# Criss-cross attention over eight images: where the row exponentials are loaded, multiplied and transposed

## The chip, the cores and the metric

The kernel runs on one core of a Trainium2 chip. The metric is the device time of one execution in microseconds. PE is the matrix engine, PEld its weight loads, DVE the vector engine, ACT the scalar engine, POOL the GpSimd engine, and SP the engine that here only issues transfers; "SPq" is SP's instruction queue.

## The reference, cut to what matters

For each of 8 images x of 512 channels and 96 rows by 96 columns, 1x1 convolutions give q, k (64 channels) and v (512 channels). Each pixel attends to the pixels of its row and of its column; one softmax spans both:

```
e_row = einsum('ncyx,ncyi->niyx', q, k)
e_col = einsum('ncyx,ncix->niyx', q, k)      # own pixel masked with -1e30
attn  = softmax(concatenate([e_row, e_col], axis=1), axis=1)
a_row, a_col = attn[:, :96], attn[:, 96:]
out = einsum('niyx,ncyi->ncyx', a_row, v) + einsum('niyx,ncix->ncyx', a_col, v)
return gamma * out + x
```

## The kernel before

**Stages.** The work is a software pipeline over images. In the *main stage* of image m the projections of its 24 blocks of 4 rows (384 pixels) run on PE (L827 for q and k, L836 for v), mixed with the averages (L873) of the image before. For each block ACT also takes the exponentials of the row energies (L480) into a two-slot staging tile `row_st`, and SP stores them to HBM (`row_exp_dram`, 144 KB a block, L280). Between two main stages lies the *weights stage* (the functions called `weights`, one per engine), in which all five engines work on one image:

1. Column energies (L899, L903) and their exponentials, 24 blocks, into `col_exp`, which is the upper 96 partitions of the output tile `kept`. A short chain on DVE (L729 to L758) then gives `row_factor` and `col_factor`, the softmax factors, in slot 3 of the tile `res`.
2. *Column weights*, 24 blocks of 96 x 384: POOL multiplies a block of `col_exp` by its factors in place (L404); PE transposes it (four transposes, L921) into one of four PSUM banks; ACT takes its high half as fp16 (L543), DVE the low half (L766).
3. *Row weights*, 24 blocks again: SP loads a block of row exponentials from HBM (L341) into one of the two slots of `row_st`; POOL multiplies it into one of two `row_weight` tiles, which are slots 0 and 1 of `res` (L415); PE transposes it (L937); ACT takes the high half (L549), DVE the low half (L778).

In the trace L404 and L415 are the POOL products of steps 2 and 3.

**Order and waits around the change.** Every engine runs its program in order, and semaphores tie them. On SP the weights stage is: loads of row blocks 0 and 1, a wait for the stores of v, a wait for the last column energies, four loads of v for the main stage (L288), then loads 2 to 23. Load i waits until POOL has multiplied block i-2 (L340), since that frees its slot. On POOL all 24 products of step 2 come first; the product of row block i then waits for its load and, from block 2 on, for PE to have transposed block i-2. PE takes row block i once it is multiplied and once the low half of block i-4 is taken (four banks). ACT's row exponentials of the next image (L476) wait until the staging slots are free of the loads.

Three instructions of the next image fall into steps 2 and 3, and only when there is a next image (seven times of eight): DVE reduces its second block (L612, between blocks 8 and 9 of step 2), ACT splits off the high half of its first block before step 3 (L460), and DVE takes the low half of that block after block 4 of step 3 (L630, `split_lo`: `xl` from the two SBUF tiles `x_ring` and `xh`). PE begins the main stage with L827 right behind its last row transpose. In the main stage POOL only adds the residual (L426) to finished blocks.

Of the kernel before, what the change touches and what calls it, by code (L numbers as in the profile page):

```python
# [16 lines left out]
S = 96  # L17
CH = C // P
L = 4
# [13 lines left out]
RR = 4  # L33
COL_SLOTS = 2
ROW_SLOTS = 4
STEPS = 2 * NB
PER_IMAGE = CH * STEPS
SEED = 1
# [29 lines left out]
def criss_cross(nc, x, wqkT, bqk, wvT, bv, gamma, out):  # L68
    ctx = ExitStack()
    with ctx:  # L70
# [66 lines left out]

        col_exp = kept[0:S, :]
        kept_by_col = kept[:, :].rearrange("p (y x) -> p x y", x=S)
        row_weight = [res[0:S, i, :] for i in range(2)]  # L140
        g_row = res[0:1, 2, 0:S].rearrange("p (b l) -> p b l", l=L)
        row_factor, col_factor = res[0:S, 3, 0:S], res[0:S, 3, S:2 * S]
        joint, col_sumT = res[0:S, 3, 2 * S:3 * S], res[0:S, 3, 3 * S:4 * S]
# [72 lines left out]
        s_cwT = sem("col_weight_transposed")  # L216
        s_cwhi = sem("colw_hi_ready")
        s_cwlo = sem("colw_lo_ready")
        s_rin = [sem(f"row_exp_loaded{i}") for i in range(2)]
        s_rw = sem("row_weight_ready")  # L220
        s_rwT = sem("row_weight_transposed")
        s_rwhi = sem("roww_hi_ready")
# [37 lines left out]
        @block.sync  # L260
        def _(sp):
            wv_in = x_ring[:, :, :].rearrange("p s n -> p (s n)")[:, 0:CH * C].rearrange("p (c n) -> p c n", c=CH)
            wqk_in = x_ring[:, :, :].rearrange("p s n -> p (s n)")[:, CH * C:CH * C + CH * P]\
                .rearrange("p (c n) -> p c n", c=CH)
            sp.dma_start(gamma_sb[:, :], gamma).then_inc(s_const, 16)
            sp.dma_start(wv_in, wvT.rearrange("(c p) n -> p c n", p=P)).then_inc(s_const, 16)
            sp.dma_start(wqk_in, wqkT.rearrange("(c p) n -> p c n", p=P)).then_inc(s_const, 16)
            sp.dma_start(bqk_sb[:, :], bqk).then_inc(s_const, 16)
            sp.dma_start(bv_sb[:, :], bv).then_inc(s_const, 16)
            for s in s_ost:  # L270
                sp.sem_inc(s, 16 * SEED)

            def store_v(m, b, j):
                sp.wait_ge(s_vlo, m * (NB * GR) + (b * GR + j + 1))
                sp.dma_start(v_dram[m, :, b * BL + j * P:b * BL + (j + 1) * P, :].rearrange("g p e -> p g e"),
                             v_st[:, j, :, :, :].rearrange("p g h c -> p g (h c)")).then_inc(s_vst[j], 16)

            def store_row_exp(m, b):
                sp.wait_ge(s_rexp, m * NB + (b + 1))
                sp.dma_start(row_exp_dram[m, :, b, :], row_st[:, b % 2, :]).then_inc(s_rst[b % 2], 16)  # L280

            def load_v(k, g, row, j):

                first = g == 0 and not row and j < VR
                if not first:
                    sp.wait_ge(s_bmm, step_at(k, g, row, j) + (SEED - VR + 1))
                lines = (v_rows if row else v_cols)[k, g, :, j * L:(j + 1) * L, :]
                sp.dma_start(v_slot[j % VR][:, :, :, :].rearrange("p l h c -> p l (h c)"), lines)\  # L288
                    .then_inc(s_vin[j % VR], 16)

            def load_res(k, g, j):
                if g == 0 and j < RR:
                    sp.wait_ge(s_rwT, k * NB + NB)
                    alone(sp)
                else:
                    sp.wait_ge(s_out, k * (CH * NB) + (SEED + g * NB + j - RR + 1))
                sp.dma_start(res[:, j % RR, :], x_chunk[k, g, j]).then_inc(s_resin[j % RR], 16)

            def store_out(k, g, j):
                sp.wait_ge(s_out, k * (CH * NB) + (SEED + g * NB + j + 1))  # L300
                sp.dma_start(out_chunk[k, g, j], kept[:, j * BL:(j + 1) * BL]).then_inc(s_ost[j % RR], 16)  # L301

            def step(k, g, row, j):
                if j + VR < NB:
                    load_v(k, g, row, j + VR)
                elif not row:
                    load_v(k, g, True, j + VR - NB)
                elif g + 1 < CH:
                    load_v(k, g + 1, False, j + VR - NB)
                if row:  # L310
                    if j >= 2:
                        store_out(k, g, j - 2)
                    if j + 2 < NB:
                        load_res(k, g, j + 2)
                    if j == NB - 1:
                        store_out(k, g, j - 1)
                        store_out(k, g, j)
                elif j >= NB - 2:
                    load_res(k, g, j - (NB - 2))

            def project(m, b, parts):

                if b > 0:
                    store_row_exp(m, b - 1)
                for q, part in enumerate(parts):
                    for s in part:
                        step(*s)
                    if q > 0:
                        store_v(m, b, q - 1)
                if b == NB - 1:  # L330
                    store_row_exp(m, b)

            def weights(k):
                for i in range(2):
                    sp.wait_ge(s_rst[i], k * (16 * NB // 2) + 16 * NB // 2)
                    alone(sp)

                def load_row_exp(i):
                    if i >= 2:
                        sp.wait_ge(s_rw, k * NB + (i - 1))  # L340
                    sp.dma_start(row_st[:, i % 2, :], row_exp_dram[k, :, i, :]).then_inc(s_rin[i % 2], 16)  # L341

                load_row_exp(0)
                load_row_exp(1)
                for i in range(GR):
                    sp.wait_ge(s_vst[i], k * (16 * NB) + 16 * NB)
                    alone(sp)
                sp.wait_ge(s_ec, k * NB + NB)
                alone(sp)
                for j in range(VR):  # L350
                    load_v(k, 0, False, j)
                for i in range(2, NB):
                    load_row_exp(i)

            for b in range(NB):
                project(0, b, [[], [], [], []])
            with sp.Fori(1, N) as m:
                weights(m - 1)
                for b, g, row, js in slots():
                    project(m, b, quarters([(m - 1, g, row, j) for j in js]))  # L360
            weights(N - 1)
            for b, g, row, js in slots():
                for j in js:
                    step(N - 1, g, row, j)
            for s in s_ost:
                sp.wait_ge(s, 16 * (SEED + N * CH * NB // RR))

        @block.gpsimd
        def _(pool):
# [19 lines left out]
            def weights(k):  # L389
# [12 lines left out]
                for i in range(NB):  # L402
# [1 line left out]
                    pool.tensor_tensor(part, part,  # L404
                                       col_factor[:, i * L:(i + 1) * L].unsqueeze(2).to_broadcast([S, L, S]),
                                       ALU.mult).then_inc(s_cw, 1)
                for i in range(2):
                    pool.wait_ge(s_ost[i], k * (16 * CH * NB // RR) + 16 * SEED)
                    alone(pool)
                for i in range(NB):  # L410
                    pool.wait_ge(s_rin[i % 2], k * (8 * NB) + (i // 2 + 1) * 16)
                    alone(pool)
                    if i >= 2:
                        pool.wait_ge(s_rwT, k * NB + (i - 1))
                    pool.tensor_tensor(row_weight[i % 2].rearrange("p (l n) -> p l n", l=L),  # L415
                                       row_st[:, i % 2, :].rearrange("p (l n) -> p l n", l=L),
                                       row_factor[:, i * L:(i + 1) * L].unsqueeze(2).to_broadcast([S, L, S]),
                                       ALU.mult).then_inc(s_rw, 1)

# [20 lines left out]
        def _(act):  # L440
# [32 lines left out]
            def row_exps(m, b):  # L473
                act.wait_ge(s_nmr, m * NB + (b + 1))
                ge(act, s_rst[b % 2], m * (8 * NB) + (b // 2) * 16)
                if b < 2:  # L476
                    ge(act, s_rw, m * NB)
                for r in range(L):
                    at = b * L + r
                    last = act.activation(row_st[:, b % 2, r * S:(r + 1) * S], er_ps[:, r * S:(r + 1) * S], ACT.Exp,  # L480
                                          bias=row_nmax[:, at:at + 1], accum_out=row_sum[:, at:at + 1])
                last.then_inc(s_rexp, 1)
# [319 lines left out]
        def _(pe):  # L802
# [89 lines left out]
            def weights(k, more):  # L892
# [36 lines left out]
                for i in range(NB):  # L929
                    if i >= 4:  # L930
                        pe.wait_ge(s_rwlo, k * NB + (i - 3))
                    else:
                        pe.wait_ge(s_cwlo, k * NB + (NB - 3 + i))
                    pe.wait_ge(s_rw, k * NB + (i + 1))
                    for r in range(L):
                        line = slice(r * S, (r + 1) * S)
                        last = pe.transpose(e_ps[i % 4][:, line], row_weight[i % 2][:, line], ident[0:S, 0:S])  # L937
                    last.then_inc(s_rwT, 1)

            turn_amax(0, 0)  # L940
# [38 lines left out]
```

## Time and profile before

| | us |
|---|---|
| three timed runs | 4442.51, 4449.99, 4461.28 (median 4449.99) |
| the profiled execution, its own time | 4445.73 |
| its span, first to last instruction | 4443.9 |
| PE busy | 3845.2 (87%) |
| DVE busy | 2583.5 (58%) |
| ACT busy | 1878.1 (42%) |
| POOL busy | 1337.3 (30%) |
| mean granted clock of PE, share of full speed | 0.848 |

Busy time is summed over the whole span, and the stages have different limits, so shares of it do not tell what a stage is worth; the stretches, the timeline and the waits of one stage do. In the profile a row of a line (say L415) gives the instructions that line of the kernel issued. "Idle before, releaser" names what ended the idle time in front of an instruction.

### The profile page before, as it was taken

To read this page: it belongs to the slowest core of one execution; us is meant where nothing else is said; L and a number is where in the kernel's file an instruction comes from. 1 tells how busy PE (TensorE), PEld (TensorE's weight loads), DVE (VectorE), ACT (ScalarE), POOL (GpSimd) and SP (SyncE) were. 2 spreads that over 40 slices of the span, in tenths; PEclk is the share of its full clock that TensorE was granted. 3 is DMA by queue.
4 is the path that set the end of the run, shared out by engine and by line. 5 is a ranking of instruction groups with operands and counts; after the bars stand their busy time and mean duration, and the time that the engine had idled before them with its cause. 6 is when DMAs were issued, how large, how long until landed. Compare 5 with 4: busy or idle time off the path is not lost.

```text
span 4443.9 us, 101687 instructions
## 1 busy us (share of the span) xinstructions
PE 3845.2 (87%) x33072; PEld 2494.2 (56%) x33072; DVE 2583.5 (58%) x4191; ACT 1878.1 (42%) x4339; POOL 1337.3 (30%) x1359
## 2 busy tenths in 40 slices
PE   7997999979998799987999789987989979998666
PEld 3455555655555555565555555555555655556565
DVE  4555656655566566665566656555656656666433
ACT  3544444444444444444444444444444444444221
POOL 0004222432234322242222522224222332224424
PEclk9985999769996799968999599995999869997555
DMA  4542888638894499836899279981889638994589
GB/s 127 155 121 68 275 278 278 193 112 268 275 287 156 142 279 291 273 108 187 282 286 283 71 237 290 287 251 44 277 274 288 209 94 275 283 289 144 169 249 287
DMA packets 1064983, 971.31 MB, mean 219 GB/s; under 512 B 68048, under 2 KB 990160, under 8 KB 1064400
## 3 DMA queue, kind: packets, MB, share of 16 engines
q1 hardware_dynamic: 963024, 813.17, 59.4%
q10 hardware_dynamic: 101376, 151.01, 10.7%
q8 instruction: 288, 4.72, 0.4%
q14 instruction: 295, 2.42, 0.2%
HBM read 633.61 MB, written 330.30 MB: 217 GB/s over the span
## 4 chain that ended last, share of the span: by engine, by line
PE 29%; DMA 24%; DVE 12%; issue 11%; SPq 9%; POOL 8%; ACT 7%; POOLq 0%; ACTq 0%; DVEq 0%
DMA res<-in_x 11%; PE bank L836 10%; PE bank L873 8%; PE bank L903 7%; DMA v_slot<-v_dram 7%; DMA row_st<-row_exp_dram 4%; DVE xl L630 4%; POOL kept L404 3%; SPq L301 2%; POOL kept L426 2%; DVE v_st L637 2%; ACT row_st L480 2%; DMA out<-kept 2%; DVE x_amax L612 2%; PE bank L899 2%
## 5 line engine op out<-in xcount | busy, mean ns | idle before, releaser
L426 POOL TENSOR_TENSOR kept<-res,kept 128x384 f32<-128x384 f32 x768 | 860.7, 1125 | 2326.3 <-DMA res<-in_x 1668.7
L836 PE MATMUL bank<-wv_hi,xh 128*128 128x512 f16 x2304 | 890.4, 386 | 0.0
L836 PE MATMUL bank<-wv_lo,xh 128*128 128x512 f16 x2304 | 885.2, 384 | 0.0
L836 PE MATMUL bank<-wv_hi,xl 128*128 128x512 f16 x2304 | 884.4, 384 | 0.0
L637 DVE SCALAR_TENSOR_TENSOR v_st<-bank,v_st 128x512 f16<-128x512 f32 x576 | 395.2, 686 | 769.7 <-ACT v_st L487 768.7
L873 PE MATMUL bank<-colw_hi,v_slot 96*128 96x96 f16 x6144 | 550.9, 217 | 154.0 <-ACT kept L496 99.3
L873 PE MATMUL bank<-roww_hi,v_slot 96*128 96x96 f16 x6144 | 537.8, 215 | 136.1 <-DMA v_slot<-v_dram 112.8
L873 PEld LDWEIGHTS bank<-colw_hi,v_slot 96*128 96x128 f16 x6144 | 470.1, 104 | 277.1 <-ACT kept L496 140.3
L660 DVE TENSOR_SCALAR kept<-bank,u_col,gbv 128x384 f32<-128x384 f32 x384 | 348.8, 929 | 472.6 <-PE bank L873 343.7
L487 ACT ACTIVATE v_st<-bank 128x512 f16<-128x512 f32 x576 | 347.4, 603 | 643.8 <-PE bank L836 641.1
L496 ACT ACTIVATE kept<-bank,gbv,u_col 128x384 f32<-128x384 f32 x384 | 372.5, 999 | 498.7 <-PE bank L873 280.9
L873 PEld LDWEIGHTS bank<-roww_hi,v_slot 96*128 96x128 f16 x6144 | 450.8, 102 | 197.8 <-issue 74.7
L654 DVE SCALAR_TENSOR_TENSOR kept<-bank,u_row,kept 128x384 f32<-128x384 f32 x768 | 453.6, 609 | 153.8 <-PE bank L873 147.7
L480 ACT ACTIVATE row_st<-bank,stats 96x96 f32<-96x96 f32 x768 | 248.4, 330 | 594.3 <-DVE stats L644 594.3
L873 PE MATMUL bank<-colw_lo,v_slot 96*128 96x96 f16 x3072 | 489.8, 216 | 0.0
L873 PE MATMUL bank<-roww_lo,v_slot 96*128 96x96 f16 x3072 | 478.3, 215 | 0.0
L630 DVE SCALAR_TENSOR_TENSOR xl<-x_ring,sc_tab,xh 128x1536 f16<-128x1536 f32 x192 | 388.3, 2022 | 1.6 <-ACT xh L460 1.6
L836 PEld LDWEIGHTS bank<-wv_hi,xl 128*128 128x128 f16 x2304 | 226.8, 98 | 283.4 <-issue 16.5
L460 ACT ACTIVATE xh<-x_ring,sc_tab 128x1536 f16<-128x1536 f32 x192 | 302.4, 1575 | 179.2 <-DVE sc_tab L626 179.2
L873 PEld LDWEIGHTS bank<-colw_lo,v_slot 96*128 96x128 f16 x3072 | 319.7, 104 | 55.6 <-issue 6.3
L612 DVE TENSOR_REDUCE x_amax<-x_ring 128x1 f32<-128x1536 f32 x192 | 333.1, 1735 | 5.2 <-DMA x_ring<-in_x 5.2
L836 PEld LDWEIGHTS bank<-wv_hi,xh 128*128 128x128 f16 x2304 | 228.0, 99 | 170.9 <-issue 7.9
(115 smaller groups left out, 5477.9 us busy)
## 6 DMA issues: line engine op xcount, KB each, us to landing
v_slot<-v_dram SPq DMA_DIRECT2D x1536, 192.0 KB, 4.2
x_ring<-in_x ACTq DMA_DIRECT2D x192, 768.0 KB, 7.1
v_dram<-v_st SPq DMA_DIRECT2D x576, 256.0 KB, 4.6
res<-in_x SPq DMA_DIRECT2D x768, 192.0 KB, 5.0
out<-kept SPq DMA_DIRECT2D x768, 192.0 KB, 5.0
row_exp_dram<-row_st SPq DMA_DIRECT2D x192, 144.0 KB, 4.7
row_st<-row_exp_dram SPq DMA_DIRECT2D x192, 144.0 KB, 2.1
x_ring<-in_wvT SPq DMA_DIRECT2D x1, 1024.0 KB, 5.7
```

Source lines behind the costliest of these rows:

```text
L426: pool.tensor_tensor(kept[:, j * BL:(j + 1) * BL], res[:, j % RR, :], kept[:, j * BL:(j + 1) * BL], ALU.add).then_inc(s_out, 1)
L480: last = act.activation(row_st[:, b % 2, r * S:(r + 1) * S], er_ps[:, r * S:(r + 1) * S], ACT.Exp, bias=row_nmax[:, at:at + 1], accum_out= ...
L487: act.activation(v_st[:, j, :, 0, :], v_ps[(b * GR + j) % 2].rearrange("p (g c) -> p g c", g=CH), ACT.Copy, scale=1.0 / P_SCALE).then_inc( ...
L496: act.activation(kept_by_col[:, j * L:(j + 1) * L, :], b_ps[j % 3].rearrange("p (l n) -> p l n", l=L), ACT.Identity, scale=u_col[:, 0:1], ...
L612: dve.tensor_reduce(x_amax[:, b % 2:b % 2 + 1], x_ring[:, b % XR, :], AX.X, ALU.max, apply_absolute_value=True).then_inc(s_amax, 1)
L630: dve.scalar_tensor_tensor(out=xl[:, b % 2, :, :].rearrange("p c n -> p (c n)"), in0=x_ring[:, b % XR, :], scalar=sc_tab[:, b, 0:1], in1=x ...
L637: dve.scalar_tensor_tensor(out=v_st[:, j, :, 1, :], in0=v_ps[(b * GR + j) % 2].rearrange("p (g c) -> p g c", g=CH), scalar=1.0 / P_SCALE, ...
L654: dve.scalar_tensor_tensor(out=kept[:, at], in0=b_ps[j % 3], scalar=u_row[:, j:j + 1], in1=kept[:, at], op0=ALU.mult, op1=ALU.add).then_in ...
L660: dve.tensor_scalar(kept_by_col[:, j * L:(j + 1) * L, :], b_ps[j % 3].rearrange("p (l n) -> p l n", l=L), u_col[:, 0:1], gbv[:, g:g + 1], ...
L836: last = pe.matmul(v_ps[(b * GR + j) % 2], v[:, b % 2, c, j * P:(j + 1) * P], w[:, c, :], start=c == 0 and i == 0, stop=c == CH - 1 and i ...
L873: last = pe.matmul(b_ps[j % 3][:, r * S:(r + 1) * S], v[:, r, half, :], a[:, j * L + r, :], start=i == 0, stop=i == 2)
L903: last = pe.matmul(e_ps[i % 4][:, line], qk_col[i % 2][0:CQ, line], k_col[i % 2][:, line], start=False, stop=r == L - 1)
```

## The change

Row block i is no longer loaded into `row_st` but into the room of block i of `col_exp`, as soon as PE has transposed the column weights out of it. POOL multiplies it there in place, and PE transposes it from there. Up to twelve loads are open (twelve semaphores; load i from 12 on waits for the product of row block i-12). All 24 loads are now issued behind the four loads of v. The waits that went with the old tiles go: POOL's for PE's transposes and for the output stores that had to leave `res`, and ACT's for the staging slots.

```
+RX = 12
...
-        row_weight = [res[0:S, i, :] for i in range(2)]
...
-        s_rin = [sem(f"row_exp_loaded{i}") for i in range(2)]
+        s_rin = [sem(f"row_exp_loaded{i}") for i in range(RX)]
...
                 def load_row_exp(i):
-                    if i >= 2:
-                        sp.wait_ge(s_rw, k * NB + (i - 1))
-                    sp.dma_start(row_st[:, i % 2, :], row_exp_dram[k, :, i, :]).then_inc(s_rin[i % 2], 16)
-
-                load_row_exp(0)
-                load_row_exp(1)
+
+                    if i >= RX:
+                        sp.wait_ge(s_rw, k * NB + (i - RX + 1))
+                        alone(sp)
+                    sp.wait_ge(s_cwT, k * NB + (i + 1))
+                    sp.dma_start(col_exp[:, i * BL:(i + 1) * BL], row_exp_dram[k, :, i, :])\
+                        .then_inc(s_rin[i % RX], 16)
+
...
                 for j in range(VR):
                     load_v(k, 0, False, j)
-                for i in range(2, NB):
+                for i in range(NB):
                     load_row_exp(i)
...
-                for i in range(2):
-                    pool.wait_ge(s_ost[i], k * (16 * CH * NB // RR) + 16 * SEED)
-                    alone(pool)
-                for i in range(NB):
-                    pool.wait_ge(s_rin[i % 2], k * (8 * NB) + (i // 2 + 1) * 16)
-                    alone(pool)
-                    if i >= 2:
-                        pool.wait_ge(s_rwT, k * NB + (i - 1))
-                    pool.tensor_tensor(row_weight[i % 2].rearrange("p (l n) -> p l n", l=L),
-                                       row_st[:, i % 2, :].rearrange("p (l n) -> p l n", l=L),
+                for i in range(NB):
+                    part = col_exp[:, i * BL:(i + 1) * BL].rearrange("p (l n) -> p l n", l=L)
+                    pool.wait_ge(s_rin[i % RX], k * (16 * NB // RX) + (i // RX + 1) * 16)
+                    pool.tensor_tensor(part, part,
                                        row_factor[:, i * L:(i + 1) * L].unsqueeze(2).to_broadcast([S, L, S]),
                                        ALU.mult).then_inc(s_rw, 1)
...
                 ge(act, s_rst[b % 2], m * (8 * NB) + (b // 2) * 16)
-                if b < 2:
-                    ge(act, s_rw, m * NB)
...
-                        line = slice(r * S, (r + 1) * S)
-                        last = pe.transpose(e_ps[i % 4][:, line], row_weight[i % 2][:, line], ident[0:S, 0:S])
+                        at = i * L + r
+                        last = pe.transpose(e_ps[i % 4][:, r * S:(r + 1) * S], col_exp[:, at * S:(at + 1) * S],
+                                            ident[0:S, 0:S])
```

## Rows read from the trace of the kernel before

**Rows 1.** The page: the span, and the chain that ended last, by line.

```profile
span 4443.9 us, 101687 instructions
...
DMA res<-in_x 11%; PE bank L836 10%; PE bank L873 8%; PE bank L903 7%; DMA v_slot<-v_dram 7%; DMA row_st<-row_exp_dram 4%; DVE xl L630 4%; POOL kept L404 3%; SPq L301 2%; POOL kept L426 2%; DVE v_st L637 2%; ACT row_st L480 2%; DMA out<-kept 2%; DVE x_amax L612 2%; PE bank L899 2%
```

**Rows 2.** Stretches: length, busy per engine (count), PE clock, DMA share, GB/s.

```profile
839.24:897.57 58.33, 49.65 (x221) 36.91 (x221) 39.95 (x91) 23.37 (x110) 19.76 (x24) 0.50 0.17 52
897.57:916.39 18.82, 17.61 (x95) 13.91 (x95) 16.37 (x27) 12.61 (x22) 18.82 (x24) 0.50 0.01 1
916.39:955.53 39.14, 20.30 (x98) 13.31 (x96) 15.57 (x26) 13.17 (x26) 20.90 (x25) 0.50 0.29 83
...
1495.75:1919.51 423.76, 386.74 (x3723) 239.77 (x3721) 252.52 (x379) 184.78 (x385) 108.63 (x98) 0.96 0.88 271
3104.31:3515.57 411.26, 377.35 (x3723) 235.99 (x3721) 249.41 (x379) 184.17 (x385) 108.28 (x98) 0.99 0.89 279
```

**Rows 3.** Timeline of POOL, first weights stage: start, length, line, count, idle before.

```profile
365.78 18.86 POOL L404 TENSOR_TENSOR kept<-kept,res 96x384 f32<-96x384 f32 x24 [11.28 <-DVE res L758]
384.60 1.62 POOL L415 TENSOR_TENSOR res<-row_st,res 96x384 f32<-96x384 f32 x2
387.89 0.82 POOL L415 TENSOR_TENSOR res<-row_st,res 96x384 f32<-96x384 f32 x1 [1.68 <-DMA row_st<-row_exp_dram]
...
422.06 1.75 POOL L415 TENSOR_TENSOR res<-row_st,res 96x384 f32<-96x384 f32 x2 [1.49 <-DMA row_st<-row_exp_dram]
```

**Rows 4.** The same, first and last products of the eighth (last) weights stage.

```profile
4120.66 1.61 POOL L415 TENSOR_TENSOR res<-row_st,res 96x384 f32<-96x384 f32 x2
...
4158.06 0.82 POOL L415 TENSOR_TENSOR res<-row_st,res 96x384 f32<-96x384 f32 x1 [1.43 <-DMA row_st<-row_exp_dram]
```

**Rows 5.** Who waited for whom: total us, times, longest us.

```profile
PE bank L937 <- POOL res L415: 147.6, 124, 3.0
POOL res L415 <- DMA row_st<-row_exp_dram: 147.6, 138, 3.0
PEld bank L937 <- DVE roww_lo L778: 144.7, 78, 3.1
```

**Rows 6.** The chain that ended last, in the first row-weight step.

```profile
388.87 2.13 DMA row_st<-row_exp_dram
...
391.17 0.83 POOL res L415
```

**Rows 7.** Timeline of SP's queue, first weights stage: the issues.

```profile
357.75 1.82 SPq L288 DMA_DIRECT2D v_slot<-v_dram  x4
385.59 35.47 SPq L341 DMA_DIRECT2D row_st<-row_exp_dram  x22
```

**Rows 8.** Issue to landing: first all of L341, then L288 from 355 to 366.

```profile
DMA to landing us min/median/max: 2.0/2.1/6.3
...
DMA to landing us min/median/max: 2.7/3.1/3.3
```

**Rows 9.** First weights stage: PE, DVE in column weights; ACT, DVE in row weights (ns).

```profile
374.31 2.79 PE L921 MATMUL bank<-ident,kept 96*96 96x96 f32 x16
...
375.11 1.74 DVE L612 TENSOR_REDUCE x_amax<-x_ring 128x1 f32<-128x1536 f32 x1
...
382.36 0.61 DVE L766 SCALAR_TENSOR_TENSOR colw_lo<-bank,g_col,colw_hi 96x384 f16<-96x384 f32 x1 [0.17 <-ACT colw_hi L543]
...
L549 ACT ACTIVATE roww_hi<-bank x24: 470/486/487, 387.6 to 424.8; 96x384 f16<-96x384 f32 x24
...
L778 DVE TENSOR_TENSOR roww_lo<-bank,roww_hi x24: 543/554/555, 388.1 to 425.4; 96x384 f16<-96x384 f32 x24
```

**Rows 10.** Main stage: three POOL additions, a DVE split among them, the second addition.

```profile
476.38 4.42 POOL L426 TENSOR_TENSOR kept<-res,kept 128x384 f32<-128x384 f32 x3 [2.93 <-DMA res<-in_x]
...
476.74 2.24 DVE L630 SCALAR_TENSOR_TENSOR xl<-x_ring,sc_tab,xh 128x1536 f16<-128x1536 f32 x1
...
L426 POOL TENSOR_TENSOR kept<-res,kept x1: 2515/2515/2515, 477.3 to 477.3; 128x384 f32<-128x384 f32 x1
```

## The prediction

> **What bounds the kernel now.** I read the page first, for the span and for what the chain that ended last is made of: the transfer of row exponentials is 4% of it, the column products of POOL 3% [rows 1]. The share is no measure of what may go, since the stretch in which that transfer matters has a limit of its own. So the second view is the stretches, one per stage, of an image in the middle [rows 2]: 58.3 us of column energies, 18.8 us of column weights, 39.1 us of row weights, then a main stage of 411 to 424 us. The two weight steps do the same 24 blocks on the same engines; DMA stands at 0.01 in the first and at 0.29 in the second, which takes twice as long. No engine is full in the second: PE 20.3 us of 39.1, POOL 20.9, DVE 15.6, ACT 13.2.
>
> The third view, POOL's timeline, tells why. Column products run without a gap, 24 in 18.86 us, a start every 0.785 us. Row products come in pairs, a pair every 3.3 us or so, and in front of each pair POOL sits idle for a transfer [rows 3]. The waits sum this up: POOL waited 147.6 us in 138 waits for the loads, and PE the same 147.6 us for POOL [rows 5]. The 144.7 us that PE's weight loads seem to wait for DVE belong to the same wait: DVE's 0.55 us a block [rows 9] can't be what paces a pair every 3.3 us. The chain shows one turn of it: load 2.13 us, product 0.83 us, next load [rows 6]. A load can start only when the product two blocks earlier has freed its slot, so landing time and product add up instead of overlapping.
>
> **The change part by part.** The sum is made against the profiled execution's own 4445.7 us (span 4443.9), which lies 4.3 us below the median of the three runs.
>
> *Length of the row step now.* From the first product's start to the last one's end it is 384.60 to 423.81 = 39.2 us in the first image [rows 3] and 4120.66 to 4158.88 = 38.2 us in the last [rows 4]; the eight read in this way give 38.2 to 40.4 us, 316.0 us together, 277.8 of them in the seven stages that have a next image.
>
> *Loads moved.* Load i starts once column block i is transposed. The first column product starts at 365.78, takes 0.82 us, and PE needs at most 0.70 us a block (16 transposes in 2.79 us) [rows 3, 9], so load 0 leaves at about 367.3 and the next ones 0.785 us apart. Landing takes 2.1 us in the middle, 6.3 at the longest [rows 8]; I take 2.1, and more than the longest is not excluded. Blocks 0 to 11 are thus there by about 378, ahead of 384.6, where POOL finishes the column products. Load 12 waits for row product 0, at 385.4, and its block is due 12 x 0.785 = 9.4 us after 384.6, which leaves 8.6 us; 6.3 would do as well. Some three loads are under way together; the nearest row for several is that of the four loads of v, 192 KB each, issued within 1.82 us [rows 7], each landed within 3.3 us [rows 8]. Their cost on the path: nothing, hidden by the column step; if that cover is gone, the rivals below have the price.
>
> *SP's queue.* All 24 loads now stand behind the four loads of v (357.75) [rows 7], and SP's new wait for the transposes holds only row loads and, behind them, the reloads of v and stores of the main stage, none of which can be issued before PE's first average. Today the last row load is issued near 421 [rows 7]; then it will be when product 11 is done, near 395. Nothing gets later.
>
> *The product.* In place in `col_exp` it has the shape and operands of the column product, so I take that one's 0.785 us from start to start [rows 3]; the old row product is also 0.82 us. 24 of them: 18.86 us. The dropped waits (POOL's for PE and for output stores, ACT's for the staging slots) had long been met: nothing.
>
> *DVE's split among them.* L630 reads two SBUF tiles. In the main stage it came up against back-to-back additions of POOL: it started inside the first, took 2.24 us, and the second addition took 2.515 us instead of 0.995 [rows 10]. So it gets in at the next boundary and POOL then stands for 1.5 us. In the new row step POOL is always busy when the split comes, seven times. I take 1.5 us each; ends: nothing, and 2.24 us.
>
> *What is late next.* POOL itself, with 48 products in a row. ACT (0.49 us), DVE (0.55) and PE (0.70) a block [rows 9] keep under 0.785. After its split DVE is behind, as it was after the reduction at 375.11 in the column step; there it waited for ACT again at 382.36 [rows 9], so it had caught up within nine blocks, and the row step has 19 left. Tail: nothing more than now, at most 2 us. PE's clock is 0.50 in the dense column step and in the thin row step alike [rows 2], so I expect it at that lower level (1.2 GHz) in the new one.
>
> *Sum.* Seven row steps of 18.86 + 1.5 = 20.4 us against 277.8: 135 us. The eighth, 18.9 against 38.2: 19.4 us. Together 154.5 us, or 4291 against the profiled execution and 4295 against the median. I say **4293 us**, 3.5% less. Main stages and energies are left as they are.
>
> **The rivals.** *A, loads at today's rate.* That the change does not do what it says: the transfers go no faster with twelve open than with two, 39.2 / 24 = 1.63 us a load. Starting at 367.3 the last lands near 407, and the step ends near 408 instead of 405: 2.6 us x 8 = 21 us, 4314. For it, that the rate with more than two open is nowhere in the trace for this transfer; against, the four loads of v.
>
> *B, the split is shut out.* POOL's products overlap slightly, a start every 0.785 us for 0.82 us. If POOL never lets DVE in, L630 starts at 403.5, ends at 405.3, and the low halves of 19 blocks queued behind it add 19 x 0.55 = 10 us; the step loses 8.6 us of its gain, seven times 60 us: 4353. Against it speaks the one case in the trace in which an addition was queued and the split still went ahead [rows 10]. The Trainium skill (SBUF — State Buffer, "Who interferes with whom") says that a DVE instruction with two SBUF inputs contends with a GpSimd instruction that reads SBUF, that whoever issues first has the shared ports for the whole instruction, and that the other blocks fully. By that rule an unbroken stream of POOL could keep DVE out, as in this rival; the trace agrees that the two exclude each other (2.24 and 2.515 us), and not that the stream keeps the turn.
>
> *C, main stages stretch.* They differ by 12.5 us for the same work [rows 2], and a start at another moment against the transfers could shift them. The seven, read in the same way, make 2918 us; all at the longest 423.8 us would be 48 us more: 4341.
>
> *D, slower than before.* Twelve transfers on one queue crowd each other until each takes L to land. The place is the ring: load 12 leaves after product 0. With L = 30 us the first block lands at 397.3, load 12 leaves near 398.2, lands at 428.2, and twelve products end near 437.7 against 423.8: 14 us x 8 = 111 us, 4557. It turns slower from L of about 23 us. For it, a landing that already varies threefold (2.1 to 6.3 us) [rows 8]; against, that none came near 23.
>
> **How the numbers follow.** My forecast has 0.83, A 0.06, B 0.04, C 0.04, D 0.03. The range: down by the hold at nothing (10.5 us) and the three runs' 7.5 us below their median, 4275; up by the hold at 2.24 (5 us), a tail of up to 2 us in eight stages (16) and the runs' 11 us above, 4325. A lies inside; left out are B, C and D, 0.11, and the rest for what I have not seen. I give 4272 to 4325. A measurement of this kernel tells about 0.5%, 22 us, from no change: all of the forecast, A, B and C are faster by more, 0.97, of which 0.01 goes to no difference for what I have not seen; D is slower, 0.03. So 0.96, 0.01 and 0.03.
>
> **What would show it.** Right: row products in POOL's timeline start 0.785 us apart behind the column products with no wait for a transfer, one of each image's (not the last's) stretched to about 2.3 us; the row step 20 us long, 19 in the last image; row loads issued from about 367 on; DMA busy in the column step. Wrong, by step: waits for transfers left in the row products (A, D); L630 far longer than 2.6 us, or starting after POOL's last product (B); row steps as forecast but main stages longer (C); ACT, DVE or PE without idle time in the row step, so that another engine sets the pace.

## The result, and the profile after

The changed kernel takes 4344.24 us (median of four runs, 4328.62 to 4351.73) against 4451.6 us: a ratio of 0.9759, with a 95% interval of 0.9731 to 0.9787. It is faster, as forecast, by 107 us and not by 155; 4344 lies above the range of 4272 to 4325.

The page of the changed kernel, its first line and the chain that ended last by line (line numbers are the changed kernel's: L406 is the column product, L412 the row product, L624 the split, L772 the low halves of the row weights, L931 their transposes, L821 the first projection, L344 the row loads):

```profile
span 4341.7 us, 101505 instructions
...
DMA res<-in_x 12%; PE bank L830 10%; PE bank L867 8%; DMA v_slot<-v_dram 8%; PE bank L897 7%; DVE xl L624 6%; POOL kept L422 3%; DVE v_st L631 3%; DMA out<-kept 3%; DVE x_amax L606 3%; PE bank L915 2%; PE bank L931 2%; ACT row_st L474 2%; SPq L301 2%; PE bank L893 2%
```

The transfer of row exponentials, 4% of the chain before [rows 1], is gone from it. The split `xl` has 6%. Its line among the costliest groups, first of the kernel before, then of the changed one (busy us, mean ns):

```profile
L630 DVE SCALAR_TENSOR_TENSOR xl<-x_ring,sc_tab,xh 128x1536 f16<-128x1536 f32 x192 | 388.3, 2022 | 1.6 <-ACT xh L460 1.6
```

```profile
L624 DVE SCALAR_TENSOR_TENSOR xl<-x_ring,sc_tab,xh 128x1536 f16<-128x1536 f32 x192 | 479.0, 2495 | 1.6 <-ACT xh L456 1.6
```

Same count, 90.7 us more. The seven splits in the row steps make 7 x 12.6 = 88 us of it: they take 14.45 us each, where they took 1.80 before. Where, the timelines of POOL, DVE and PE in the first weights stage of the changed kernel show:

```profile
365.78 18.87 POOL L406 TENSOR_TENSOR kept<-kept,res 96x384 f32<-96x384 f32 x24 [11.28 <-DVE res L752]
384.61 18.86 POOL L412 TENSOR_TENSOR kept<-kept,res 96x384 f32<-96x384 f32 x24
...
388.13 2.59 DVE L772 TENSOR_TENSOR roww_lo<-bank,roww_hi 96x384 f16<-96x384 f32 x5 [1.23 <-ACT roww_hi L543]
390.64 14.45 DVE L624 SCALAR_TENSOR_TENSOR xl<-x_ring,sc_tab,xh 128x1536 f16<-128x1536 f32 x1
405.01 8.28 DVE L772 TENSOR_TENSOR roww_lo<-bank,roww_hi 96x384 f16<-96x384 f32 x15
...
405.61 8.27 PE L931 MATMUL bank<-ident,kept 96*96 96x96 f32 x60 [12.90 <-DVE roww_lo L772]
413.72 0.33 PE L821 MATMUL bank<-xh,wqk_hi 128*128 128x384 f16 x1
```

POOL is as forecast and better: 24 row products in 18.86 us without a gap, where before it idled ahead of each pair [rows 3]. But the split starts at 390.64 and lasts 14.45 us, until 1.6 us after POOL's last product ends at 403.47: POOL's remaining stream, then the split's own 1.81. Nineteen low halves stand behind it on DVE (this view of DVE ends at 413, after fifteen of them). PE stops for 12.90 us with its four banks full, then transposes the fifteen blocks that are left, and the first projection starts at 413.72, 29.1 us after the first row product. Before, it was 40.0 us. The forecast has 20.4 us in POOL; with the 0.8 us from POOL's last product to the projection, as before the change, that would have been 21.2.

The loads in SP's timeline, and then the time from issue to landing of all of them:

```profile
367.70 26.91 SPq L344 DMA_DIRECT2D kept<-row_exp_dram  x24
```

```profile
DMA to landing us min/median/max: 2.1/2.3/3.7
```

They leave from 367.7, forecast 367.3, and land within 3.7 us; no row product waits for one. Who waited for whom, in place of [rows 5]:

```profile
ACT roww_hi L543 <- PE bank L931: 117.2, 109, 13.3
...
PEld bank L931 <- DVE roww_lo L772: 98.2, 30, 13.2
PE bank L931 <- DVE roww_lo L772: 90.3, 7, 12.9
```

Seven waits of 12.9 us by PE for DVE are what took the place of the 138 short ones of POOL for the loads.

Over the whole span the account closes. From the first row product to the first projection, seven images: 283.3 us before, 204.3 after (28.8 to 29.4 each). From the last image's first row product to the end: 323.3 and 303.9, a gain of 19.4, the forecast's own figure; that image has no split. Main stages, seven, first projection to the next image's first column copy: 2912.7 and 2909.2. 79.0 + 19.4 + 3.5 = 101.9 us of the 102.2 between the spans. The seven row steps are 204.3 - 7 x 21.2 = 55.9 us longer than forecast, and 4291.2 + 55.9 - 3.5 = 4343.6, where the profiled execution took 4343.5.

### The profile page after: what moved, and what is told of

The parts are those of the page before. It is cut to its first block, busy times and chain, and to the rows that moved or that the text cites. A ratio compares the mean times of both kernels' runs of the same rounds, so it can differ in the third digit from the quotient of the medians.

```text
span 4341.7 us, 101505 instructions
## 1 busy us (share of the span) xinstructions
PE 3802.8 (88%) x33072; PEld 2484.5 (57%) x33072; DVE 2672.4 (62%) x4191; ACT 1875.2 (43%) x4339; POOL 1321.1 (30%) x1359
## 4 chain that ended last, share of the span: by engine, by line
PE 34%; DMA 23%; DVE 15%; issue 10%; SPq 8%; ACT 7%; POOL 3%; POOLq 0%; ACTq 0%; DVEq 0%
DMA res<-in_x 12%; PE bank L830 10%; PE bank L867 8%; DMA v_slot<-v_dram 8%; PE bank L897 7%; DVE xl L624 6%; POOL kept L422 3%; DVE v_st L631 3%; DMA out<-kept 3%; DVE x_amax L606 3%; PE bank L915 2%; PE bank L931 2%; ACT row_st L474 2%; SPq L301 2%; PE bank L893 2%
## 5 line engine op out<-in xcount | busy, mean ns | idle before, releaser
L624 DVE SCALAR_TENSOR_TENSOR xl<-x_ring,sc_tab,xh 128x1536 f16<-128x1536 f32 x192 | 479.0, 2495 | 1.6 <-ACT xh L456 1.6
```

Source lines behind the costliest of these rows:

```text
L624: dve.scalar_tensor_tensor(out=xl[:, b % 2, :, :].rearrange("p c n -> p (c n)"), in0=x_ring[:, b % XR, :], scalar=sc_tab[:, b, 0:1], in1=x ...
```

## The experiments

All edits are to the changed kernel. The ratio behind a time is to the kernel before, timed along with that run. Times of single executions scatter: the seven main stages alone, whose instructions none of these edits touches, made between 2879 and 2937 us in the profiled runs. So where a run has no interval, the row step in its profile decides.

**One sequencer instruction between products.**

```
                     pool.wait_ge(s_rin[i % RX], ...)
+                    alone(pool)
```

> One semaphore increment is put between POOL's wait for a load and its row product, as it stood in the old loop; all else is the changed kernel. Theory T: DVE's split is slow (14.45 us instead of 1.81) because it needs the SBUF ports that POOL's products hold without a break, and 19 blocks queue behind it, some 8 us a stage in seven stages. T1: any instruction of POOL's sequencer between two products, as between the additions of the main stage, lets the split in; then the split takes at most 2.7 us, one product of each image is held some 1.5 us, and the time is about 4291 us. T2: only real idle time of POOL lets it in; then the split stays at 14 us and the time at 4344. Rival R (the split is slow for another reason, such as the row loads that land in SBUF beside it or PE reading the same tile): split and time unchanged.

```profile
385.21 18.89 POOL L413 TENSOR_TENSOR kept<-kept,res 96x384 f32<-96x384 f32 x24
...
391.26 14.46 DVE L625 SCALAR_TENSOR_TENSOR xl<-x_ring,sc_tab,xh 128x1536 f16<-128x1536 f32 x1
```

4332.11 us, ratio 0.9761 (0.9733 to 0.979): no change against the changed kernel. The products still start 0.785 us apart: POOL's sequencer does its increments while earlier products run, several ahead of the engine (in this stage the last increment ends at 397.12, the last product starts at 403.26). T1 falls, T2 stands.

**POOL idle for a moment between all products.**

```
+                    if i >= 1:
+                        pool.wait_ge(s_rw, k * NB + i)
```

> Before each row product POOL waits until its product before is complete, so that it is idle for a moment between all of them; all else is the changed kernel. T: the split gets in at the next boundary and takes 1.8 to 2.7 us; the products start 0.9 to 1.0 us apart, the row step takes 22 to 25 us, and the time is 4300 to 4330 us. R: the split stays at 14 us or so, as loads and transposes go on as before, and with slower products the time is 4344 or above.

DVE's split in the first weights stage, and all 192 row products (min/median/max ns):

```profile
391.73 1.80 DVE L626 SCALAR_TENSOR_TENSOR xl<-x_ring,sc_tab,xh 128x1536 f16<-128x1536 f32 x1
```

```profile
L414 POOL TENSOR_TENSOR kept<-kept,res x192: 823/823/2436, 385.0 to 4041.8; 96x384 f32<-96x384 f32 x192
```

4313.48 us, ratio 0.9714 (0.9687 to 0.974). The split takes 1.80 us and one product is held to 2.4 us. Loads land and PE transposes beside it as before, so R falls in the two forms that were named: what kept the split out is POOL's unbroken stream. The breaks cost 0.18 us a product (24.6 us a row step less the hold, 0.965 us from start to start), which takes back part of the gain.

**The split last.**

```
-                    if more and i == 4:
+                    if more and i == NB - 1:
                         split_lo(k + 1, 0)
```

> DVE takes the split after the last low half of the row step instead of after block 4; POOL, the loads and PE are those of the changed kernel. T: the split runs at 1.8 us, no block queues behind it, PE's first projection starts some 22.5 us after the first row product instead of 29.1, and the time is 4344 less 7 x 6.6 = 46 us: about 4298 us. R (the split is slow of itself in this place because loads and transposes go on): the loads are over by then, so it is quick as well, and this run alone doesn't tell R from T; that the queue behind the split is what costs would still be shown by 4298, and refuted by 4344.

```profile
405.33 0.55 DVE L772 TENSOR_TENSOR roww_lo<-bank,roww_hi 96x384 f16<-96x384 f32 x1 [0.23 <-ACT roww_hi L543]
405.80 1.80 DVE L624 SCALAR_TENSOR_TENSOR xl<-x_ring,sc_tab,xh 128x1536 f16<-128x1536 f32 x1
...
407.66 0.50 PE L821 MATMUL bank<-xh,wqk_hi 128*128 128x384 f16 x1 [2.89 <-DVE xl L624]
```

4307.72 us (four runs, 4286.78 to 4323.64; expected about 4298), ratio 0.9686 (0.9649 to 0.9724); the row step takes 22.8 us to the first projection (384.86 to 407.66), expected 22.5. The queue behind the split is what cost.

**Three loads open.**

```
-RX = 12
+RX = 3
```

> Three loads are open instead of twelve; the place and the early start of the loads are those of the changed kernel. T: a load leaves when the product three blocks earlier is done and lands 2.3 us later, so the products start about 1.05 us apart and POOL waits some 0.25 us before each; the split gets in and takes at most 2.7 us. The row step takes 25 to 27 us in all eight images; time 4330 to 4350 us, with the split no longer in it. R: the split stays at 14 us since loads land beside it as before, and the step is as long as with twelve or longer: 4350 to 4400.

```profile
POOL kept L412 <- DMA kept<-row_exp_dram: 50.5, 99, 1.9
```

4350.16 us, ratio 0.9794 (0.9752 to 0.9836), at the edge of what was expected. POOL waits for loads again and is 27 to 29 us at the row products of the seven stages with a split (expected 25 to 27); the split in the row step takes 1.81 to 2.01 us. The two effects cancel: a row step some 9 us slower in POOL ends where the stream's does, since DVE is not shut out. Twelve open loads are worth nothing over three, that these runs can tell, while the split stands in its place.

**Two breaks, where the split comes up.**

```
+                    if i in (8, 9):
+                        pool.wait_ge(s_rw, k * NB + i)
```

> POOL waits for its own product before, as in the run with the wait at every product, but only ahead of products 8 and 9, between which the split comes up (it starts in product 7 in the changed kernel); all else is the changed kernel. T2 (real idle time of POOL lets the split in): the split takes 1.8 to 2.7 us, one product of each image is held some 1.6 us, the other products start 0.785 us apart, the row step takes 20.5 to 21.5 us in POOL, and the time is 7 x 7.4 = 52 us under the changed kernel's: a ratio of about 0.964 to the kernel before. If a break must be there all along, or must fall at another point: the split stays at 12 to 14 us and the ratio at 0.976.

```profile
384.53 20.56 POOL L414 TENSOR_TENSOR kept<-kept,res 96x384 f32<-96x384 f32 x24
...
390.56 1.90 DVE L626 SCALAR_TENSOR_TENSOR xl<-x_ring,sc_tab,xh 128x1536 f16<-128x1536 f32 x1
...
405.88 0.53 PE L823 MATMUL bank<-xh,wqk_hi 128*128 128x384 f16 x1
```

4289.61 us (six runs, 4283.29 to 4309.9), ratio 0.9672 (0.9643 to 0.9701): faster than the changed kernel, whose interval it does not touch, and than the kernel before. It has the lowest ratio of the versions that leave nothing out, though its interval overlaps that of the split moved last. The row step of POOL takes 20.56 us where the forecast had 20.4, and 21.35 us to the first projection, against 21.2. The forecast's 4293 is a ratio of 0.9647 to the 4449.99 it started from, inside this interval; that the times themselves are only 3 us apart is partly luck, as the kernel before took 4435.94 us beside these runs. With the split let in, the forecast's sum holds.

**The split with one SBUF input.** The low half of each image's first block (from the second image on) is left out; a product with a PSUM column, spread over the row, stands in its place. The edit as it reads for that one call:

```
                 dve.scalar_tensor_tensor(out=xl[...], in0=x_ring[:, b % XR, :], scalar=sc_tab[:, b, 0:1],
-                                         in1=xh[:, b % 2, :, :].rearrange("p c n -> p (c n)"),
-                                         op0=ALU.mult, op1=ALU.subtract)
+                                         in1=bank[4][:, SC_AT + 2:SC_AT + 3].to_broadcast([P, CH * BL]),
+                                         op0=ALU.mult, op1=ALU.mult)
```

> The split of the first block of each image keeps its place, shape and first operand, but its second operand is a PSUM column spread over the row instead of the high half in SBUF (so the low half of that block is not computed, a product stands in its place). T with two SBUF inputs as the cause: the split runs at about 1.8 us beside POOL's unbroken products, nothing queues behind it, and the time is about 4285 to 4295 us. Rival: any long instruction of DVE on SBUF is shut out by the stream: it stays at 14 us and the time at 4344.

```profile
384.87 18.86 POOL L412 TENSOR_TENSOR kept<-kept,res 96x384 f32<-96x384 f32 x24
...
390.91 1.80 DVE L624 SCALAR_TENSOR_TENSOR xl<-x_ring,sc_tab,bank 128x1536 f16<-128x1536 f32 x1
```

4286.7 us. Same place, same size, same unbroken stream, and 1.80 us instead of 14.45: the second SBUF input is the condition. The run changes two things about that operand, its place and that it is one column spread. That the place is enough, rows of before show: the column low halves, the same operation with one full operand from PSUM and one from SBUF, took 0.61 us each beside the unbroken column products [rows 9]. The long reduction with one SBUF input ran there too, in 1.74 us.

**Is it the form of the products?** The additions of the main stage had let the split in [rows 10]. POOL's row step was made in five other forms, all without the row factors: squares on 96 partitions; squares on 128; the addition of a second tile, in flat rows on 128 partitions, as in the main stage; the product with that tile; the addition of each block to itself. The line taken out stands once, and so does the line of the two squares. The four forms on 128 partitions also set the 32 partitions outside the row blocks to zero at the start.

```
-                    pool.tensor_tensor(part, part, row_factor[...].to_broadcast([S, L, S]), ALU.mult)
+                    pool.tensor_tensor(part, part, part, ALU.mult)
...
+                    pool.tensor_tensor(part, qk_all[:, i * BL:(i + 1) * BL], part, ALU.add)
...
+                    pool.tensor_tensor(part, qk_all[:, i * BL:(i + 1) * BL], part, ALU.mult)
...
+                    pool.tensor_tensor(part, part, part, ALU.add)
```

> POOL squares each row block in place instead of multiplying it by the spread factors (so the row factors are left out); 96 partitions as before. In the main stage a split got in between two additions that overlapped as closely (39 to 45 ns) as the products do. If the spread operand makes the difference (a full second operand, as the additions have, leaves the ports free between two instructions): the products start 0.9 to 1.0 us apart, the split takes 2.0 to 2.7 us, time about 4300 to 4325. If the 96 partitions or something else make it: split 14 to 18 us, time 4344 or more.

> As the run before it, POOL squares each row block in place, but on all 128 partitions (the lower factor rows are left out, and 32 partitions of old values are squared with them). If the 96 partitions of the products make the difference to the additions of the main stage: the split takes 2.0 to 2.7 us here and stays at 14 us or more in the run before. If neither operand nor partitions: it stays at 14 us or more in both, and the additions of the main stage let the split in for another reason (they wait for semaphores that come just then).

> POOL's row step is made like the additions of the main stage: 128 partitions, flat rows of 384, it adds another tile (the kept q and k of the block) to the row block instead of multiplying by the factors. The additions of the main stage start 0.95 us apart when queued, and let the split in. If the form of the instruction (addition, flat rows, two tiles) makes the difference: products start about 0.95 us apart, the split takes 2.0 to 2.7 us, one addition is held 1.5 us, time about 4310 to 4330 us. If not: the split waits for the last of the stream, some 17 us, and the time is 4360 or more.

> As the run before it, but a multiplication: two tiles, flat rows, 128 partitions. If the addition as such matters, the split is shut out here (14 us) and not there; if two tiles or flat rows matter, it gets in in both (2.0 to 2.7 us).

> POOL adds each row block to itself in place, 128 partitions, rows in four pieces: the squaring run with an addition in place of the multiplication. If the addition as such matters: starts 0.95 us apart, split at most 2.7 us. If two tiles or flat rows matter: starts 0.785 us apart, split 14 us.

The split in the first weights stage in these five, one timeline each, in that order (with POOL's stream for the third):

```profile
391.31 14.45 DVE L624 SCALAR_TENSOR_TENSOR xl<-x_ring,sc_tab,xh 128x1536 f16<-128x1536 f32 x1
```

```profile
390.75 14.44 DVE L626 SCALAR_TENSOR_TENSOR xl<-x_ring,sc_tab,xh 128x1536 f16<-128x1536 f32 x1
```

```profile
385.02 22.88 POOL L414 TENSOR_TENSOR kept<-qk_all,kept 128x384 f32<-128x384 f32 x24
...
391.87 17.65 DVE L624 SCALAR_TENSOR_TENSOR xl<-x_ring,sc_tab,xh 128x1536 f16<-128x1536 f32 x1
```

```profile
391.57 17.69 DVE L624 SCALAR_TENSOR_TENSOR xl<-x_ring,sc_tab,xh 128x1536 f16<-128x1536 f32 x1
```

```profile
391.43 14.43 DVE L624 SCALAR_TENSOR_TENSOR xl<-x_ring,sc_tab,xh 128x1536 f16<-128x1536 f32 x1
```

4354.69, 4342.95, 4364.36, 4360.96 and 4343.03 us. All shut it out to the end of the stream, the third too, which is the main stage's own addition: 24 in 22.88 us, 0.95 us from start to start. Operation, operands and partitions make no difference.

**How many products in hand?** POOL may take up product i only when product i - 2 (then i - 4, i - 8) is complete.

```
+                    if i >= 2:
+                        pool.wait_ge(s_rw, k * NB + (i - 1))
```

> POOL may take up a row product only when the product two before it is complete, so one product is always ready behind the running one, without idle time, but no more than one; all else is the changed kernel. Theory Q: POOL takes up many products ahead (their loads are long there), and the split gets the ports only behind those taken up before it asked; in the main stage at most one addition was ready. Then the split takes 1.8 to 3.5 us here, products start 0.785 us apart but for one hold, POOL's row step takes some 20.5 us, and the ratio to the kernel before is about 0.965. Rival H: whatever is queued keeps the turn, and only idle time of POOL passes it on: split 14 us, ratio 0.976.

> The same with four products in hand. Q: the split waits for the rest of the running product and at most three more: 3.5 to 5.2 us in all; time some 4290 to 4300. H: 14 us and 4344.

> The same with eight in hand. Q: the split waits for the rest of the running product and up to seven more: 5 to 8.3 us in all, and blocks queue behind it for a while; time some 4300 to 4320. If POOL's own depth is less than eight, the split takes what that depth gives. H: 14 us and 4344.

POOL and DVE with two in hand, then DVE with four and with eight:

```profile
384.78 18.85 POOL L414 TENSOR_TENSOR kept<-kept,res 96x384 f32<-96x384 f32 x24
...
390.81 14.44 DVE L626 SCALAR_TENSOR_TENSOR xl<-x_ring,sc_tab,xh 128x1536 f16<-128x1536 f32 x1
```

```profile
390.48 14.44 DVE L626 SCALAR_TENSOR_TENSOR xl<-x_ring,sc_tab,xh 128x1536 f16<-128x1536 f32 x1
```

```profile
390.43 14.44 DVE L626 SCALAR_TENSOR_TENSOR xl<-x_ring,sc_tab,xh 128x1536 f16<-128x1536 f32 x1
```

Ratio 0.9727 (0.9699 to 0.9754) with two; single executions of 4335.62 and 4308.32 us with four and eight, whose seven row steps are the same 204 us to the first projection as the changed kernel's, so that the difference lies elsewhere (with eight, 30 us of it in main stages). 14.44 us in all three: H stands, Q falls. One product in hand behind the running one is enough to keep the turn, although with two in hand every product from the second on became ready only after the split had asked: the split starts at 390.81, the wait of the product that starts at 391.84 passed at 391.14.

**The loads behind the column step.** The kernel with two breaks, but no early start:

```
-                    sp.wait_ge(s_cwT, k * NB + (i + 1))
+                    sp.wait_ge(s_cwT, k * NB + NB)
```

> The two-break kernel, but no row load leaves before the last column block is transposed; still twelve open. It weighs the early start by itself. The first load then leaves near 385.7 and lands near 388, POOL idles some 3.3 us before its first row product, and the twelve loads behind it come faster than POOL takes them, so no further wait: 3.3 to 4 us a stage, 27 to 32 us in eight, about 4315 to 4325 us. If twelve loads together are slow (only seen spread out so far), there are waits for loads inside the row step as well and the time is 4330 or more.

```profile
387.85 20.56 POOL L414 TENSOR_TENSOR kept<-kept,res 96x384 f32<-96x384 f32 x24 [3.38 <-DMA kept<-row_exp_dram]
```

4317.22 us, as expected: one wait of 3.38 us a stage, and no other, with twelve loads issued in a row. The early start by itself is worth 8 x 3.38 = 27 us; the greater part of the gain is there without it, with more loads open than two.

## Why the prediction was wrong

*What bounded the row step* was right: with the loads open ahead, POOL's waits for them are gone and the products run 0.785 us apart in 18.86 us.

*Loads, queue, product, last image* were right: first load 0.4 us from the forecast, landing 2.3 us in the middle and 3.7 at most where 8.6 were free, products at the column product's pace, 19.4 us gained in the image without a split.

*The step that failed is "DVE's split among them"*: "it gets in at the next boundary and POOL then stands for 1.5 us". It stood outside for the whole stream. Instead of seven holds of 1.5 us there were seven queues of 19 blocks behind DVE, 8.0 us a stage (29.2 against 21.2), 56 us. That is rival B, which was given 0.04 and a time of 4353; it priced the stage at 8.6 us, 0.6 too high, and its written working does not give that price: 19 x 0.55 = 10 us behind 405.3 would be more. PE needs only fifteen of the nineteen low halves before the projection, since a transpose waits for the low half of the block four before it: 8.28 us on DVE, the first of them from 405.01.

*Why the row misled.* The case in [rows 10] was read as an addition queued behind another: the second starts 0.05 us before the first ends, just as the products overlap. The split took 2.24 us of which 1.81 are its own, so it had the ports from 477.17. POOL's sequencer at that moment, in the kernel before (instructions that don't count as busy; behind the lengths in ns stand the first and the last start in us, here the same):

```profile
L239 POOLq EVENT_SEMAPHORE  x1: 17/17/17, 477.0 to 477.0; - x1
...
L425 POOLq ALU_OP  x1: 32/32/32, 477.1 to 477.1; - x1
...
L423 POOLq ALU_OP  x1: 32/32/32, 477.2 to 477.2; - x1
```

The increment of L239 stands right behind the addition's wait for its residual's load, which had therefore passed only by 476.98. L425's register instruction, for the addition's second wait, ended at 477.09; L423's belongs to the next addition's wait and comes behind the second one. Where nothing was in its way, an addition started 0.09 us after the end of L425's (488 additions of this trace). The second addition could thus have started at 477.18, and the split had the ports from 477.17. It started at its usual distance from the first, 0.95 us, and found them taken. The trace of before has seven splits against two additions that close: in each, the moment from which the second could have started lies between 0.03 us before and 0.19 us after the split got the ports. In the row step everything a product waits for was there long before, and with two in hand the sequencer passed its wait some 0.7 us ahead of the start, so the product could have started 0.45 us before the ports came free: it kept the turn. What was read as a queue was a near miss. This is read from the traces; no run shifted an addition of the main stage to test it. I should have looked at what the second addition had waited for, and when that came; a row of DVE against POOL in a stretch where POOL's instructions are ready far ahead did not exist in the trace of before, and the case should have been bounded from both sides up to the whole stream.

*The rule of the Trainium skill* (SBUF — State Buffer, "Who interferes with whom"), which stood behind rival B, is borne out where these runs reach: two SBUF inputs on DVE and POOL's reads exclude each other (14.45 us), one SBUF input does not (1.80 us). I gave the one row more weight than the rule's reading, without asking whether that row showed a stream.

*The other rivals* had no part: A and D (the loads) with 3.7 us to land at the most, C (main stages) with 2909 us against 2913.

## What to carry to other kernels

Before a waiting engine is turned into an unbroken stream, list what was living in its gaps: here a vector instruction with two SBUF inputs had found its turn only because GpSimd kept waiting. If such an instruction must run beside a GpSimd stream, give it a moment in which GpSimd has nothing in hand (a wait for its own product before, ahead of two products of 24, cost about 0.4 us a stage, estimated from 0.18 us a break, and the stage went from 29.2 to 21.35 us), move it out of the stream, or have it read one operand from PSUM (1.80 us beside the stream). Two instructions that overlap in a timeline were not necessarily queued: see when the second one's last wait passed.

## What the runs showed of the hardware that was not expected

A stream of GpSimd instructions keeps a two-input vector instruction out to its end, 12.6 to 15.9 us beyond its own 1.81 here, with only one instruction in hand at a time; the first moment without one in hand passes the turn. GpSimd itself pays nothing for it (the products start 0.785 us apart throughout), so its row in the profile looks perfect.

PE's clock: in the stretch in which PE catches up after its 12.9 us stop it is granted more than in the same work at POOL's pace. Stretches of the changed kernel's second weights stage, row products, then the rest up to the first projection, with PE's clock as third figure from the end, and then the first main stage:

```profile
904.47:923.34 18.87, 8.10 (x42) 5.55 (x40) 17.09 (x9) 6.72 (x13) 18.87 (x25) 0.50 0.33 95
923.34:933.29 9.95, 7.81 (x61) 6.81 (x62) 9.51 (x18) 6.23 (x14) 0.00 (x0) 0.71 0.00 0
...
413.72:827.32 413.60, 377.37 (x3719) 236.46 (x3717) 252.30 (x381) 184.16 (x385) 109.69 (x97) 0.99 0.89 278
```

It is 0.71 of full speed on average in the catch-up, so it rose from the lower level (1.2 GHz) to the upper (2.4 GHz) within those 10 us, and the first projection took 0.33 us, against 0.53 us in the kernel with two breaks, whose PE comes out of the row step at 0.50. No run here was made to find out why.
